# First attention: S in 32-row array tiles, V's product ahead of P V, Q and K ahead of the router's product

**Profile.** One profiled execution on the slowest core, in us unless ns is written; L12 is line 12 of the kernel. 1 busy time (PEld: TensorE's weight loads), 2 busy tenths in 40 slices (PEclk: granted clock), 3 DMA queues, 4 the chain that ended last, 5 costly groups with the idle time before them and its releaser, 6 DMA issues. The chain is left out here.

```text
span 775.4 us, 24344 instructions
## 1 busy us (share of the span) xinstructions
PE 645.0 (83%) x8474; PEld 542.8 (70%) x8474; DVE 610.5 (79%) x1908; ACT 519.6 (67%) x1170; POOL 488.3 (63%) x629
## 2 busy tenths in 40 slices
PE   0588976978878758898875779999999999999965
PEld 0467765766767545788865768888888888888853
DVE  6389999999999761586646788888888888888883
ACT  0589977878879227444424577877787777877773
POOL 3434446657557564354457888888888888887550
PEclk9989999999899659899989999999999999999995
DMA  5590001101100010354520001010001100110000
GB/s 158 161 313 27 20 26 36 42 29 42 35 28 23 21 38 32 104 140 132 142 61 26 13 16 27 29 30 26 24 26 30 30 19 27 30 30 19 10 12 15
DMA packets 52239, 39.67 MB, mean 51 GB/s; under 512 B 7192, under 2 KB 48792, under 8 KB 51736
## 3 DMA queue, kind: packets, MB, share of 16 engines
q1 hardware_dynamic: 35216, 24.07, 10.5%
q0 software_dynamic: 4096, 8.40, 3.6%
q10 hardware_dynamic: 12808, 5.65, 2.6%
HBM read 25.38 MB, written 12.71 MB: 49 GB/s over the span
## 5 line engine op out<-in xcount | busy, mean ns | idle before, releaser
L528 POOL TENSOR_TENSOR p_pr<-p_pr,p_rc 128x512 f32<-128x512 f32 x64 | 67.8, 1061 | 75.0 <-DVE p_rc L649 73.6
L481 ACT ACTIVATE p_qm<-ps_q,p_bqm,cst 128x128 f32<-128x128 f32 x256 | 92.9, 468 | 0.9
L535 POOL DMA_INDIRECT slots_in<-p_x,idx_all x64 | 64.0, 999 | 32.3 <-DVE idx_all L635 17.4
L1283 POOL DMA_INDIRECT p_gy<-slots_out,idx_all x64 | 70.9, 1107 | 19.9 <-issue 15.2
L1187 PEld LDWEIGHTS p_w<-l_wo,p_oT 128*128 128x128 f32 x512 | 64.7, 200 | 21.4 <-issue 12.0
L341 PE MATMUL ps_s<-p_kb,p_qm 128*128 128x128 f32 x512 | 73.4, 305 | 0.0
L1187 PE MATMUL p_w<-l_wo,p_oT 128*128 128x128 f32 x512 | 66.2, 285 | 8.0 <-ACT p_oT L1243 6.6
L341 PEld LDWEIGHTS ps_s<-p_kb,p_qm 128*128 128x128 f32 x512 | 71.0, 222 | 0.0
L862 POOL COPY p_gus<-gu 128x256 f32 x80 | 34.4, 431 | 54.7 <-PE p_psg L878 45.3
L1310 POOL TENSOR_TENSOR p_vd<-p_vd,l_bv 128x1024 f32<-128x1024 f32 x27 | 63.8, 2365 | 0.0
L1142 PE MATMUL p_r<-p_xT,l_wq 128*128 128x128 f32 x512 | 62.8, 276 | 0.7 <-ACT p_xT L1240 0.7
(11 more groups left out here) (213 smaller groups left out, 1903.5 us busy)
## 6 DMA issues: line engine op xcount, KB each, us to landing
p_xe<-slots_in SPq DMA_DIRECT2D x80, 64.0 KB, 2.1
slots_out<-p_ye ACTq DMA_DIRECT2D x80, 64.0 KB, 2.0
p_cT<-in_ctx_twice SPq DMA_DIRECT2D x32, 128.0 KB, 2.0
x_all<-in_x SPq DMA_DIRECT2D x8, 256.0 KB, 6.5
out_x<-p_y SPq DMA_DIRECT2D x32, 64.0 KB, 1.6
p_cT<-in_ctx_turned SPq DMA_DIRECT2D x27, 64.0 KB, 1.8
slots_in<-p_zeros SPq DMA_DIRECT2D x1, 1024.0 KB, 5.1
gu<-in_L_ffn_gate_w SPq DMA_DIRECT2D x1, 1024.0 KB, 6.3
```

Of the source, the lines that this page charges most:

```text
L481: last = act.activation(qm[p][:, :, j, :], ps_q[:, 0, :].rearrange("p (b s) -> p b s", b=2), ACT.Identity, bias=bqm[:, j:j + 1], scale=mas ...
L528: g.tensor_tensor(probs, probs, rc[p][:, 8 * b:8 * b + 8].unsqueeze(2).broadcast_to([P, 8, S]), ALU.mult).then_inc(pr_done, 1)
L535: g.indirect_dma_start(xbuf, bass.IndirectOffsetOnAxis(ap=idx_all[:, t, k:k + 1], axis=0), x2[:, t, :], None, bounds_check=ZERO - 1, oob_i ...
L1283: g.indirect_dma_start(gy[p][k][:, :], None, ybuf, bass.IndirectOffsetOnAxis(ap=idx_all[:, t, k:k + 1], axis=0)).then_inc(got[p], 16)
```

**Starting point.**

| what | value |
|---|---|
| median of three runs | 774.66 us (772.92 to 775.38) |
| profiled execution | 777.34 us, span 775.4 us |
| PE, VectorE (DVE), ScalarE (ACT), GpSimd (POOL) busy in the span | 83%, 79%, 67%, 63% |
| VectorE busy, 40 to 100 us | 56.57 of 60 us |
| S on PE, 100 to 280 us | 49.6 us in 336 records |
| masked copies of Q on ACT, 100 to 280 us | 58.1 us in 160 copies |
| granted TensorE clock, 100 to 280 us | 0.88 |

**Task.**

```python
q, k, v = heads(layernorm(x) @ Wq + bq), heads(ctx @ Wk + bk), heads(ctx @ Wv + bv)   # 16 heads of 8
s = where(|i - j| <= 64, q @ k.T / sqrt(8), -inf)      # S = 64: the mask leaves all
x = x + softmax(s) @ v @ Wo + bo
# then, for the experts: logits = layernorm(x) @ router_w; softmax; top 2 of 16;
# rank of each token in its expert (cumulative sum); tokens scattered to the experts' slots
```

**Modification.** S: Q has four masked copies, K one; each head's product takes 32 rows and 64 columns of the array, 32 products a tile in two halves, with O's product of tile t-2 between them. V is laid out so that P V gives O turned at once, in accumulating pairs; one copy by ScalarE takes the place of two steps of VectorE. V's copy moves to ScalarE; its bias goes through Wo into bo once, at the start. On TensorE the turning of x now stands behind S, V's product between the turnings of P and P V, Q and K ahead of the router's product, which waits for one V copy more than before. VectorE's residual and its statistics move between the maxima and differences, one tile later; the router's work lies one tile later too.

```diff
-        X2, LOG, RANK, SCAT = -5, -6, -7, -10
-        BACK, AHEAD = 10, 4
+        X2, LOG, RANK, SCAT = -6, -7, -8, -11
+        BACK, AHEAD = 11, 3
+        ORDER = (0, 1)
...
-                    for b in range(2):
-                        ge(pe, sub_done, 2 * t - 1 + b)
-                        for j in range(4):
-                            last = pe.matmul(ps_s[:, b, j, :, :], qm[p][:, b, 2 * j:2 * j + 2, :], kb[p][:, b, :, :], start=True, stop=True)
-                        last.then_inc(s_mm, 1)
+                    ge(pe, sub_done, 2 * t)
+                    for n in range(4):
+                        b, j, jp = n // 2, n % 2, 0
+                        for r, x in ((0, 0), (1, 1), (0, 1), (1, 0)):
+                            rows = slice(32 * (2 * r + jp), 32 * (2 * r + jp) + 32)
+                            ins = pe.matmul(ps_s[64 * x:64 * x + 64, r, b, jp, j, :], qm[p][rows, b, 2 * j + x, :], kT[p][rows, b, :], start=True, stop=True)
+                            if n == 3:
+                                ins.then_inc(s_half, 1)
...
+                if ts.has(-2):
+                    t, p = ts.at(-2)
+                    pe.wait_ge(oT_done, t + 1)
+                    ge(pe, x1_done, t)
+                    pe.matmul(ps_o[:, 256:256 + D], oT[p % 2][:, :], wo[:, :], start=True, stop=True).then_inc(ao_mm, 1)
+                if ts.has(0):
+                    t, p = ts.at(0)
+                    p %= 2
+                    pe.wait_ge(s_half, 4 * t + 4)
...
+                if ts.has(2):
+                    t, p = ts.at(2)
+                    pe.wait_ge(xln_done, t + 1)
+                    ge(pe, x2T_done, t - 2 + LOG)
...
+                if ts.has(1):
+                    t, p = ts.at(1)
+                    ge(pe, vb_done, t)
+                    if ts.full(LOG - 1):
+                        ge(pe, lg_read, ts.lap(LOG - 1) + 1)
+                    if ts.full(RANK - 1):
+                        ge(pe, rk_done, ts.lap(RANK - 1) + 1)
+                    for b in range(2):
+                        last = pe.matmul(ps_v[:, 128 * b:128 * b + 128], cT[p][:, b, :, :], wv[:, :], start=True, stop=True)
+                    last.then_inc(v_mm, 1)
                 if ts.has(-1):
                     t, p = ts.at(-1)
                     p %= 2
+                    pe.wait_ge(vb_done, t + 1)
                     ge(pe, x1_done, t)
+                    ge(pe, oT_done, t)
+                    pe.wait_ge(pT_done, 2 * t + 2)
                     for b in range(2):
-                        pe.wait_ge(pT_done, 2 * t + 1 + b)
-                        for j in range(4):
-                            last = pe.matmul(ps_o[32 * j:32 * j + 32, b, :], vb[p][:, b, j, :, :], pT[p][:, b, j, :], start=True, stop=True)
-                    last.then_inc(o_mm, 1)
+                        for x in range(2):
+                            for q in range(4):
+                                ins = pe.matmul(ps_o[32 * q:32 * q + 32, S * b:S * b + S], vb[p][:, b, q, 40 * x:40 * x + 32],
+                                                pT[p][:, q // 2, 2 * b + q % 2, S * x:S * x + S], start=(x == 0), stop=(x == 1))
+                                if b == 1 and x == 1:
+                                    ins.then_inc(o_mm, 1)
+                if ts.has(2):
+                    t, p = ts.at(2)
+                    pe.wait_ge(xT_done, t + 1)
+                    ge(pe, k_done, t)
+                    ge(pe, qm_done, t)
+                    pe.wait_ge(c_ld[p], (ts.lap(2) + 1) * 16)
+                    pe.matmul(ps_q[:, 0, :], wq[:, :], xT[p % 2][:, :], start=True, stop=True)
+                    pe.matmul(ps_q[:, 1, :], wk[:, :], cT[p][:, :, 0, :], start=True, stop=True).then_inc(qk_mm, 1)
                 if ts.has(LOG):
                     t, p = ts.at(LOG)
                     pe.wait_ge(x2T_done, t + 1)
 
-                    pe.wait_ge(vb_done, (t + 1 - LOG) if not isinstance(t, int) else min(t + 1 - LOG, NT))
+                    pe.wait_ge(vb_done, min(t + 2 - LOG, NT))
...
+                    act.wait_ge(sub_done, 2 * t + 1)
+                    act.activation(pr[p][:, 0, :, :, :, :], pr[p][:, 0, :, :, :, :], ACT.Exp, scale=D0 ** -0.5).then_inc(exp_done, 1)
+                    act.wait_ge(sub_done, 2 * t + 2)
+                    act.activation(pr[p][:, 1, :, :, :, :], pr[p][:, 1, :, :, :, :], ACT.Exp, scale=D0 ** -0.5).then_inc(exp_done, 1)
+                if ts.has(-1):
+                    t, p = ts.at(-1)
+                    act.wait_ge(o_mm, 4 * t + 4)
+                    ge(act, ao_mm, t - 1)
+                    act.activation(oT[p % 2][:, :], ps_o[:, 0:P], ACT.Copy).then_inc(oT_done, 1)
+                if ts.has(1):
+                    t, p = ts.at(1)
+                    act.wait_ge(v_mm, t + 1)
+                    for j in range(2):
+                        rows = slice(64 * j, 64 * j + 64)
+                        last = act.activation(vb[p % 2][rows, :, :, :].rearrange("p b g (x m) -> p (b g) x m", m=48)[:, :, :, 16 * j:16 * j + 8],
+                                              ps_v[rows, 0:256].rearrange("p (n j x c) -> p n j x c", j=2, x=2, c=D0)[:, :, j, :, :], ACT.Copy)
+                    last.then_inc(vb_done, 1)
                 if ts.has(2):
                     t, p = ts.at(2)
                     p %= 2
                     act.wait_ge(qk_mm, t + 1)
-                    ge(act, s_mm, 2 * t - 2)
-                    for r in range(2):
-                        rows = slice(64 * r, 64 * r + 64)
-                        last = act.activation(kb[p][rows, :, r, :], ps_q[rows, 1, :].rearrange("p (b s) -> p b s", b=2), ACT.Identity, bias=bk[rows, :])
-                    last.then_inc(k_done, 1)
-                    for j in range(8):
+                    ge(act, s_mm, 4 * t - 4)
+                    act.activation(kT[p][:, :, :].rearrange("p b s -> p (b s)"), ps_q[:, 1, :], ACT.Identity, bias=bk[:, :]).then_inc(k_done, 1)
+                    for j in range(4):
...
+                    v.wait_ge(s_mm, 4 * t + 4)
...
-                    v.tensor_scalar(od[:, :, :], ps_o[:, 0:2, S:2 * S], odd, None, ALU.mult).then_inc(od_done, 1)
...
+                    v.tensor_reduce(mx[p][:, 0:8], ps_s[:, 0, :, :, :, :].rearrange("p b i j k -> p (b i j) k"), AX.X, ALU.max).then_inc(max_done, 1)
+                statistics(ts)
+                if ts.has(0):
+                    t, p = ts.at(0)
+                    p %= 2
+                    v.wait_ge(max_done, 2 * t + 1)
+                    v.tensor_tensor(pr[p][:, 0, :, :, :, :].rearrange("p b i j k -> p (b i j) k"), ps_s[:, 0, :, :, :, :].rearrange("p b i j k -> p (b i j) k"),
+                                    mx[p][:, 0:8].unsqueeze(2).broadcast_to([P, 8, S]), ALU.subtract).then_inc(sub_done, 1)
+                if ts.has(-2):
+                    t, p = ts.at(-2)
+                    v.wait_ge(ao_mm, t + 1)
+                    v.wait_ge(bo_done, t + 1)
+                    v.tensor_tensor(mid(x_all, t), ps_o[:, 256:256 + D], mid(x_all, t), ALU.add).then_inc(x1_done, 1)
+                if ts.has(0):
+                    t, p = ts.at(0)
+                    p %= 2
+                    v.tensor_reduce(mx[p][:, 8:16], ps_s[:, 1, :, :, :, :].rearrange("p b i j k -> p (b i j) k"), AX.X, ALU.max).then_inc(max_done, 1)
+                if ts.has(-2):
+                    t, p = ts.at(-2)
+                    ge(v, mv2_done, t)
+                    v.wait_ge(x1_done, t + 1)
+                    v.bn_stats(stat2[:, :], mid(x_all, t)).then_inc(st2_done, 1)
+                if ts.has(0):
+                    t, p = ts.at(0)
+                    p %= 2
+                    v.wait_ge(max_done, 2 * t + 2)
+                    v.tensor_tensor(pr[p][:, 1, :, :, :, :].rearrange("p b i j k -> p (b i j) k"), ps_s[:, 1, :, :, :, :].rearrange("p b i j k -> p (b i j) k"),
+                                    mx[p][:, 8:16].unsqueeze(2).broadcast_to([P, 8, S]), ALU.subtract).then_inc(sub_done, 1)
                 rank(ts, 0)
                 top(ts, 0)
-                if ts.has(-1):
-                    t, p = ts.at(-1)
-                    v.wait_ge(od_done, t + 1)
-                    v.scalar_tensor_tensor(oT[p % 2][:, :, :], ps_o[:, 0:2, 0:S], even, od[:, :, :], ALU.mult, ALU.add).then_inc(oT_done, 1)
+                sums(ts, 0)
                 rank(ts, 1)
                 top(ts, 1)
+                inverses(ts, 0)
...
-                if ts.has(1):
-                    t, p = ts.at(1)
-                    v.wait_ge(v_mm, t + 1)
-                    ge(v, o_mm, t - 1)
-                    for r in range(2):
-                        rows = slice(64 * r, 64 * r + 64)
-                        ins = v.tensor_tensor(
-                            vb[p % 2][rows, :, :, r, :],
-                            ps_v[rows, 0:256].rearrange("p (b r j c) -> p b r j c", b=2, r=2, j=4)[:, :, r, :, :],
```

(164 more changed lines are left out.)

36 lines of the change are left out of this document (11 added, 25 removed).

**Effect.** Change in run time: +1.8%.

The kernel takes 790.54 us (median of 4 runs, 787.87 to 792.32) against 775.02 us before; the ratio is 1.0182 (95% interval 1.0154 to 1.0211). Medians are over all runs of a kernel and ratios over its undisturbed ones, so the two can differ a little. The profiled spans are 790.5 and 775.4 us.

The account below looks back on a forecast made before the run. VectorE, with hardly a gap in the first attention, was taken to bound it; new waits outweigh its relief by about 2.4 us per four turns, 17 to 19 us over seven to eight groups. Forecast 792 us, 768 to 810 in 8 of 10.

Parts of the forecast that it names:

- The chain to the logits: Logits turn: router's product waits for V's copy; logits at about 5.4 us instead of 3.60, VectorE stalls about 2 us.
- Ordinary turns at 6.6 us instead of 6.1: First attention's two ordinary turns per four: router, S and next maximum follow V's copy, at about 6.6 us, not 6.1.
- The ranking turn: First attention's turn that ranks: VectorE stalls some 1.5 us for V's copy, more than the 1.1 saved; 0.6 net loss.
- VectorE's relief of 1.1 us a turn: First attention: V's copy and two steps turning O leave VectorE, saving some 1.1 us a turn, 34 us if alone limiting.
- The sum over groups: First attention: each group of four turns costs about 2.4 us more, over seven to eight groups 17 to 19 us.
- The rival: ScalarE's copies come early, stalls shrink to half a microsecond, two thirds of relief kept: 753 us; faster by over 0.3%: 0.22.

**Why the prediction was right, and where its sum was not.**

The forecast was 792 us, between 768 and 810; the kernel took 790.54. The main cause of the loss is the router's wait for V's copy. With that copy moved between the two exponentials (and V's buffers doubled so that it may), and no other instruction of ScalarE or TensorE moved, the kernel took 768.3 us instead of 790.5, and 0.9% less than before the change instead of 1.8% more. The second cause is TensorE's granted clock, 0.74 instead of 0.92 in the middle of the stage: with unused products that kept TensorE busy in its waits, and the wait itself left in, the kernel took 780.4 us. With both repairs it took 764.0. That the total came so near is in part luck, as two of the steps below show.

- **The chain to the logits: right, its length a little less.** It was put at 5.4 us from the turn's first maximum and measured 4.91 us: the second difference ended at 3.01 us instead of 3.2, and the exponential with O's and V's copies took 1.23 us instead of 1.7. The stall was put at about 2 us and measured 1.91, as VectorE was ready earlier too. The order explains it: V's product comes first in a bank that it shares with logits and ranks, so the router's product has to let V's copy finish, and that copy stood behind an exponential that waits for VectorE's last difference. The kernel orders TensorE's writes and the other engines' reads by whole banks. The Trainium skill, PSUM — Partial Sum Buffer, section "PSUM bank collisions raise a hardware error", says that two engines must be kept from one bank and quadrant of partitions at a time. No run here took that guard away; the run with the copy early only met it sooner.
- **Ordinary turns at 6.6 us instead of 6.1: right at the full clock** (6.59 us at a granted 1.00, where the router's product waited 1.34 us for V's copy), but 7.15 and 7.75 us where the clock was 0.64 and 0.81. Before the change these turns lasted 6.20 to 6.25 us rather than 6.1.
- **The ranking turn: the step failed, though its stall of 1.5 us was near (1.76).** The stall was put to the same wait for V's copy. In the change the router's product of the ranking turn waited 0.0 to 0.3 us; TensorE itself was late, after 1.62 us of waiting for the normalised x and at a granted 0.66 in that turn. That the stall came near was luck. Two causes would each hold the ranks up alone: with the full clock and V's copy left late the stall was 1.29 us, with the copy early and the low clock 1.37, with both repaired 0.24. The turn was to lose 0.6 us net and lost 2.0 (8.68 to 10.71 us). With the clock at 1.00 it still took 9.59, with the copy early as well 8.5 to 8.8. The missing terms are the clock, TensorE's wait for x, and a product of VectorE's that took 1.13 us beside GpSimd's scaling instead of 0.28.
- **VectorE's relief of 1.1 us a turn: mis-sized.** With the copy early, an ordinary turn in which VectorE has no gap lasted 5.96 us against 6.20 to 6.25 before, a relief of about 0.25. The normalisation of x took 1.08 us in it instead of 0.34: it now falls under GpSimd's scaling of P, and takes 0.35 us where GpSimd has finished, as in the logits turn at 169.44 us. The Trainium skill, GPSIMD Engine Reference, section "Specifications", says that GpSimd shares its SBUF interfaces with VectorE and that some VectorE instructions contend for them. The traces agree so far as the normalisation stretches under GpSimd's work, while a sum of P at 151.33 us kept its 0.69 us under the scaling from 151.18. That the shared interfaces are the reason was not tested.
- **The sum over groups hit the total by luck, with errors that cancelled.** It had 2.4 us a group over seven to eight groups; two slips in its terms, 0.6 for 1.5 less 1.1 in the ranking turn and 0.4 for 6.6 less 6.1 in each ordinary one, cancel. Measured were 3.0 and 5.1 us (33.2 and 35.2 against 30.1), but only some five groups lie between the first logits and the last maximum; the turns ahead of the first logits turn lasted 6.2 us on average instead of 6.4, the first maximum came 3.2 us earlier, and what follows the last one took 2.7 us longer. None of these was in the sum.
- **The rival, that ScalarE's copies come early enough for 753 us, did not happen,** but the runs point the way that it named: with the copy placed early the kernel did go below the time before, to 768.3 us, and with the clock helped as well to 764.0.

Undoing the order, with V's product behind the router's again, gave a ratio of 1.0001 (0.9962 to 1.0039) to before. It took the router's wait away, but TensorE then waited for P's copies ahead of P V, and ran whole turns at half the clock (9.25 us instead of 6.10). What that order would cost at a steady clock stays open. So does the price of the other move on TensorE, the turning of x behind S, which made it wait 23.3 us for the normalised x from 100 to 262 us: no run took it back.

**What to carry to other kernels.**

A product moved ahead on TensorE moves its bank's readers too: before reordering, follow the copy that frees the bank and see what it stands behind on its own engine. Work taken off the busiest engine is worth only what its next instruction gains; look at what that instruction will now run beside. And where TensorE gets waits or less work, read the granted clock in each stage before pricing its products.

**What the runs showed of the hardware.**

- TensorE stayed at a granted clock of 0.50 through two whole turns, 18.5 us, in which its records filled 8.7 of every 9.25 us, and the turns took 9.25 us instead of 6.10. In the kernel after, eight successive turns were granted 0.64 to 1.00.
- In the kernel after, two kinds of VectorE instructions under GpSimd's scaling lasted about as long as that took to end: the normalisation of x 1.08 us from 152.38 us, with GpSimd's two instructions from 151.18 to 153.37, against 0.35 us; and a product 1.13 us from 177.91 us, with GpSimd's from 177.85 to 178.89, against 0.28. Others kept their length there: a sum of P took 0.69 us from 151.33.
- S in 32-row tiles: 64 records in two stretches of 0.69 us at the full clock, against 1.95 us for 16 records of the whole array; with O's product between them, TensorE's next product starts 1.67 us after the start of a tile's S (158.62 to 160.29 us), where it was 1.79 before (150.49 to 152.28), so the tiles alone changed little on that path.
